# Regrouping the statistics, gates and maxima of the first images, and loads in one piece in the middle

**Profile.** How to read it: one execution, slowest core, us unless ns; L and a number is a source line. 1 busy time by engine, 2 the same in 40 slices (tenths; PEclk the granted TensorE clock), 3 DMA queues, 4 the chain that set the end, 5 groups by cost and what they waited for, 6 DMA issues and landing times.

```text
span 741.2 us, 14400 instructions
## 1 busy us (share of the span) xinstructions
PE 626.5 (85%) x5738; PEld 258.3 (35%) x5738; DVE 688.1 (93%) x555; ACT 572.6 (77%) x700; POOL 571.7 (77%) x420
## 2 busy tenths in 40 slices
PE   1889999999999888888888888888888888888894
PEld 0333333333333333333333333333333333333341
DVE  6899999999999999999999999999999999999955
ACT  6778898888888877878877878878788778788730
POOL 6779888898887888877779777779777788777710
PEclk9999999999999999999999999999999999999998
DMA  9998999999999999999999999999999999999878
GB/s 360 423 349 334 400 422 423 423 430 425 425 431 426 426 430 426 427 429 428 426 426 426 423 426 427 420 423 422 424 429 420 421 416 412 421 424 419 359 288 295
DMA packets 38547, 303.54 MB, mean 410 GB/s; under 512 B 7568, under 2 KB 14032, under 8 KB 14928
## 3 DMA queue, kind: packets, MB, share of 16 engines
q1 hardware_dynamic: 38336, 302.48, 98.2%
q10 hardware_dynamic: 144, 0.13, 0.1%
HBM read 151.60 MB, written 150.99 MB: 408 GB/s over the span
## 4 chain that ended last, share of the span: by engine, by line
DMA 59%; DVE 22%; issue 7%; PE 5%; POOL 3%; SPq 2%; ACT 1%; DVEq 0%; POOLq 0%; ACTq 0%
DMA x_out<-x_sb 55%; DVE x_sb L476 12%; DVE strip_max L437 8%; DMA x_sb<-x_in 4%; POOL sums L285 2%; SPq L219 1%; PE ab_ps L564 1%; PE ab_ps L575 1%; PE c_ps L587 1%; SPq L217 1%; PE ab_ps L547 1%; DVE stats L429 1%; DVE stats L424 1%; PE ab_ps L555 0%; ACT f_sb L373 0%
## 5 line engine op out<-in xcount | busy, mean ns | idle before, releaser
L476 DVE SCALAR_TENSOR_TENSOR x_sb<-c_ps,zbias,x_sb 128x1536 f32<-128x1536 f32 x190 | 342.1, 1801 | 7.3 <-PE c_ps L587 7.3
L437 DVE TENSOR_REDUCE strip_max<-x_sb 128x3 f32<-128x1536 f32 x192 | 332.5, 1735 | 0.3 <-DMA x_sb<-x_in 0.3
L285 POOL TENSOR_TENSOR sums<-sums,x_sb 128x1152 f32<-128x1152 f32 x120 | 317.3, 2644 | 12.9 <-DMA x_sb<-x_in 0.2
L351 ACT ACTIVATE squares<-x_sb,ref 128x2304 bf16<-128x2304 f32 x128 | 282.9, 2210 | 39.7 <-DMA x_sb<-x_in 35.1
L285 POOL TENSOR_TENSOR sums<-x_sb 128x1152 f32<-128x1152 f32 x60 | 159.7, 2662 | 78.2 <-DMA x_sb<-x_in 75.1
L587 PE MATMUL c_ps<-fields,tapw 32*128 32x384 f32 x1520 | 180.3, 531 | 13.1 <-DVE x_sb L476 12.4
L547 PE MATMUL ab_ps<-x_sb,w_fold 128*32 128x480 f32 (+2 forms) x1536 | 157.6, 536 | 27.3 <-ACT fields L385 26.4
L373 ACT ACTIVATE f_sb<-ab_ps,fbias 128x480 f32<-128x480 f32 (+1 forms) x192 | 115.7, 631 | 58.6 <-PE ab_ps L547 55.1
L575 PE MATMUL ab_ps<-s_sb,const_sb 32*128 32x384 f32 x1152 | 137.7, 488 | 12.9 <-ACT s_sb L380 12.9
L564 PE MATMUL ab_ps<-f_sb,stw 128*32 128x392 f32 x1152 | 139.4, 497 | 6.5 <-ACT f_sb L373 6.5
L575 PEld LDWEIGHTS ab_ps<-s_sb,const_sb 32*128 32x128 f32 x1152 | 71.8, 184 | 71.2 <-ACT s_sb L380 34.5
(11 more groups left out here) (49 smaller groups left out, 225.2 us busy)
## 6 DMA issues: line engine op xcount, KB each, us to landing
x_sb<-x_in SPq DMA_DIRECT2D x124, 1152.0 KB, 16.1
x_out<-x_sb SPq DMA_DIRECT2D x60, 2304.0 KB, 21.5
x_out<-x_sb SPq DMA_DIRECT2D x12, 768.0 KB, 4.8
x_sb<-x_in SPq DMA_DIRECT2D x6, 768.0 KB, 8.2
const_sb<-const_in SPq DMA_DIRECT2D x1, 352.5 KB, 10.7
const_sb<-const_in ACTq DMA_DIRECT2D x1, 128.0 KB, 4.8
w_sb<-w_in SPq DMA_DIRECT2D x1, 64.0 KB, 10.7
vec_sb<-vec_in SPq DMA_DIRECT2D x1, 2.5 KB, 11.1
```

What stands on the lines that cost most here:

```text
L285: nc.gpsimd.tensor_tensor(to, quarter(h, 0) if j == 1 else to, quarter(h, j), ALU.add).then_inc(summed, 1)
L351: nc.scalar.activation(squares[:], half(h)[:, j * QPIX:(j + 1) * QPIX], ACT.Square, bias=ref[:, m:m + 1], scale=-1.0, accum_out=stats_of(m ...
L437: nc.vector.tensor_reduce(strip_max[:, p, :], blocks, AX.XY, ALU.max).then_inc(maxed, 1)
L476: nc.vector.scalar_tensor_tensor(part, c_banks(h, g)[:, :, 0:GPIX], zbias[:], part, ALU.add, ALU.add).then_inc(c_added, 1)
```

**Timings so far.**

| what | value |
|---|---|
| time, median of 3 | 742.3 us |
| profiled execution | 743.02 us, its span 741.2 us |
| mean granted TensorE clock | 0.996 |
| VectorE (DVE) busy | 688.1 us, 93% |
| TensorE (PE) busy | 626.5 us, 85% |
| ScalarE (ACT) / GpSimd (POOL) busy | 572.6 / 571.7 us, 77% each |
| add into x, DVE L476 | x190, 1801 ns each |
| strip maximum, DVE L437 | x192, 1735 ns each |
| sum of pixels, POOL L285 | x120 and x60, 2644 and 2662 ns each |
| HBM traffic | 151.60 MB read, 150.99 MB written, 408 GB/s over the span |
| load of a half, in two DMAs of 1152 KB | 16.1 us from issue to landing (median) |
| store of a half, 2304 KB | 21.5 us from issue to landing (median) |

**Computes.**

```python
def gn(v, G=32, eps=1e-5):            # mean and variance over 4 channels x all pixels
    ...
    return ((g - m) / jnp.sqrt(s + eps)).reshape(v.shape)
def conv(x, w1, b1, wk, bk, b_adap, w_fuse, b_fuse):
    f = relu(conv1x1(x, w1, b1))                                     # 128 -> 32 channels
    pooled = x.reshape(N, C, 3, H // 3, 3, W // 3).max(axis=(3, 5))  # 3 x 3 blocks
    g = relu(conv1x1(pooled, w1, b1))                                # the gates
    W_dyn = wk[None, None, :, None, None] * g[:, :, None, :, :] + bk[None, None, :, None, None]
    y = depth_grouped_conv3x3(f, W_dyn) + b_adap                     # one group per image
    return conv1x1(y, w_fuse, b_fuse)                                # 32 -> 128 channels
out = x + conv(gn(x), ...)
```

**Change tried.** In the first two images: the two totals of half 1 are both taken on ScalarE; GpSimd folds the two quarter sums of half 3 before VectorE totals them; the reference pixel of image 1 is taken ahead of image 0's statistics, and the second warm-up block of matmuls (rouse) no longer waits for the statistics' result; image 1's gates are summed and taken behind the third group, in a spare part of another PSUM bank. Strip maxima run two strips later than before in steps 1 to 11, one strip later in steps 12 to 23, and as before afterwards. Loads of the first eight and last four halves stay in two parts, all others become one DMA.

```diff
--- before.py
+++ after.py
@@ -36,6 +36,7 @@
 
 
 UPPER = HROWS // 2
+PARTED = 4
 
 
 GROUPS = 3
@@ -52,6 +53,7 @@
 SUMPIX = HPIX // 4
 AHEAD = 3
 EARLY = 4
+LATE = 12
 
 
 REFS = 3
@@ -113,6 +115,7 @@
         c_ps = ctx.enter_context(nc.psum_tensor("c_ps", [P, 4, BANK], f32))
 
         gate_ps = c_ps[:, 3, 400:400 + TAPS + 1]
+        first_gate_ps = ab_ps[:, 3, 400:400 + TAPS + 1]
         stat_ps = c_ps[:, 3, 416:424]
         ref_ps = c_ps[:, 3, 440:440 + N]
         zb_ps = c_ps[:, 3, 432:433]
@@ -178,16 +181,23 @@
         def loads(h):
             return 16 * (h // SLOTS + (h % SLOTS >= HALVES))
 
+        def in_parts(h):
+            return h < SLOTS or h >= STEPS - PARTED
+
         def here(eng, h, first, last):
 
             if h < HALVES:
                 for j in range(first // 16, (last + 15) // 16):
                     eng.wait_ge(x_first[3 * h + j], 16)
             else:
-                if first < UPPER:
+                if first < UPPER or not in_parts(h):
                     eng.wait_ge(x_loaded[h % SLOTS], loads(h))
-                if last > UPPER:
-                    eng.wait_ge(x_loaded_low[h % SLOTS], loads(h))
+                if last > UPPER and in_parts(h):
+                    eng.wait_ge(x_loaded_low[h % SLOTS], 16 if h < SLOTS else 32)
+
+
+        def gate_of(n):
+            return first_gate_ps if n == 1 else gate_ps
 
 
         def stats_of(m):
@@ -214,10 +224,13 @@
             def load(h):
                 if h >= SLOTS:
                     sp.wait_ge(x_stored[h % SLOTS], stored(h - SLOTS))
-                sp.dma_start(half(h)[:, 0:UPPER * WID], dram(x_d, h)[:, 0:UPPER * WID]
-                             ).then_inc(x_loaded[h % SLOTS], 16)
-                sp.dma_start(half(h)[:, UPPER * WID:HPIX], dram(x_d, h)[:, UPPER * WID:HPIX]
-                             ).then_inc(x_loaded_low[h % SLOTS], 16)
+                if in_parts(h):
+                    sp.dma_start(half(h)[:, 0:UPPER * WID], dram(x_d, h)[:, 0:UPPER * WID]
+                                 ).then_inc(x_loaded[h % SLOTS], 16)
+                    sp.dma_start(half(h)[:, UPPER * WID:HPIX], dram(x_d, h)[:, UPPER * WID:HPIX]
+                                 ).then_inc(x_loaded_low[h % SLOTS], 16)
+                else:
+                    sp.dma_start(half(h), dram(x_d, h)).then_inc(x_loaded[h % SLOTS], 16)
 
             def store(h):
                 sp.wait_ge(c_added, GROUPS * (h + 1))
@@ -264,15 +277,19 @@
                 here(pool, h, 2 * CROWS * j, 2 * CROWS * (j + 1))
                 if h == 2 and j == 0:
                     pool.wait_ge(first_by_dve, 1)
-                if h == 3 and j == 0:
-                    pool.wait_ge(first_by_act, 1)
-                if h == 3 and j == 1:
-                    pool.wait_ge(first_by_dve, 2)
+                if h == 3:
+                    pool.wait_ge(first_by_act, 1 + j)
                 nc.gpsimd.tensor_tensor(sums[h % 2][:, j * SUMPIX:(j + 1) * SUMPIX], quarter(h, 2 * j),
                                         quarter(h, 2 * j + 1), ALU.add).then_inc(summed, 1)
 
+
+            def fold_pair():
+                pool.wait_ge(summed, 2 * EARLY)
+                nc.gpsimd.tensor_tensor(sums[1][:, 0:SUMPIX], sums[1][:, 0:SUMPIX], sums[1][:, SUMPIX:2 * SUMPIX],
+                                        ALU.add).then_inc(summed, 1)
+
             def sums_before(h):
-                return 2 * min(h, EARLY) + 3 * max(h - EARLY, 0)
+                return 2 * EARLY + 1 + 3 * (h - EARLY)
 
             def sum_quarter(h, j):
                 if j == 1:
@@ -324,6 +341,7 @@
             for h in range(HALVES, EARLY):
                 pair(h, 0)
                 pair(h, 1)
+            fold_pair()
             for t in range(1, STEPS):
                 n, k = t // HALVES, t % HALVES
                 ahead = t + AHEAD < STEPS
@@ -352,14 +370,16 @@
                                      bias=ref[:, m:m + 1], scale=-1.0,
                                      accum_out=stats_of(m)[:, 4 + p:5 + p]).then_inc(squared, 1)
 
-            def first_total():
-                act.wait_ge(summed, 3)
-                part = sums[1][:, 0:SUMPIX]
-                nc.scalar.activation(part, part, ACT.Copy, accum_out=stats_of(0)[:, 1:2]).then_inc(first_by_act, 1)
+
+            def first_total(j):
+                act.wait_ge(summed, 3 + j)
+                part = sums[1][:, j * SUMPIX:(j + 1) * SUMPIX]
+                nc.scalar.activation(part, part, ACT.Copy, accum_out=stats_of(0)[:, 1 + j:2 + j]
+                                     ).then_inc(first_by_act, 1)
 
             def total(h):
                 wait(act, totalled, h - HALVES)
-                act.wait_ge(summed, 2 * EARLY + 3 * (h + 1 - EARLY))
+                act.wait_ge(summed, 2 * EARLY + 1 + 3 * (h + 1 - EARLY))
                 part = sums[h % 2][:, 0:SUMPIX]
                 nc.scalar.activation(part, part, ACT.Copy,
                                      accum_out=stats_of(h // HALVES)[:, h % HALVES:h % HALVES + 1]
@@ -389,7 +409,8 @@
             for h in range(HALVES):
                 square(h, 0)
                 square(h, 1)
-            first_total()
+            first_total(0)
+            first_total(1)
             square(2, 0)
             square(2, 1)
             act.wait_ge(f_zeroed, 1)
@@ -418,15 +439,14 @@
                 dve.wait_ge(zb_ready, 1)
 
 
-            def first_total(k):
-                part = sums[0][:] if k == 0 else sums[1][:, SUMPIX:2 * SUMPIX]
-                dve.wait_ge(summed, 2 if k == 0 else 4)
-                nc.vector.tensor_reduce(stats_of(0)[:, 2 * k:2 * k + 1], part, AX.X, ALU.add
-                                        ).then_inc(first_by_dve, 1)
+            def first_total():
+                dve.wait_ge(summed, 2)
+                nc.vector.tensor_reduce(stats_of(0)[:, 0:1], sums[0][:], AX.X, ALU.add).then_inc(first_by_dve, 1)
 
             def second_total(k):
-                dve.wait_ge(summed, 2 * (HALVES + k + 1))
-                nc.vector.tensor_reduce(stats_of(1)[:, k:k + 1], sums[k][:], AX.X, ALU.add).then_inc(totalled, 1)
+                dve.wait_ge(summed, 6 if k == 0 else 2 * EARLY + 1)
+                part = sums[0][:] if k == 0 else sums[1][:, 0:SUMPIX]
+                nc.vector.tensor_reduce(stats_of(1)[:, k:k + 1], part, AX.X, ALU.add).then_inc(totalled, 1)
 
             def strip_maximum(h, j):
                 m, p = h // HALVES, 3 * (h % HALVES) + j
@@ -456,10 +476,10 @@
 
             def take_gates(n):
                 dve.wait_ge(gates_summed, n + 1)
-                nc.vector.scalar_tensor_tensor(fbias[:], gate_ps[:, TAPS:TAPS + 1], -1.0, b1, ALU.mult,
+                nc.vector.scalar_tensor_tensor(fbias[:], gate_of(n)[:, TAPS:TAPS + 1], -1.0, b1, ALU.mult,
                                                ALU.add).then_inc(fbias_ready, 1)
                 dve.wait_ge(fbias_ready, n + 1)
-                g = gate_ps[0:CM, 0:TAPS].rearrange("p (q k) -> p q k", q=1).to_broadcast([CM, CHUNKS, TAPS])
+                g = gate_of(n)[0:CM, 0:TAPS].rearrange("p (q k) -> p q k", q=1).to_broadcast([CM, CHUNKS, TAPS])
                 at = tapsel[:, :].rearrange("p (q k) -> p q k", q=CHUNKS)[:, :, 0:TAPS]
                 nc.vector.tensor_scalar(at, g, fbias[0:CM, :], 0.0, ALU.add, ALU.max
                                         ).then_inc(tapsel_ready, 1)
@@ -475,24 +495,35 @@
                 part = group(h, g)
                 nc.vector.scalar_tensor_tensor(part, c_banks(h, g)[:, :, 0:GPIX], zbias[:], part, ALU.add,
                                                ALU.add).then_inc(c_added, 1)
+
+
+
+            def strips_due(t, g):
+                late = 2 if t < LATE else 1 if t < 2 * LATE else 0
+                return max(3 * EARLY, min(3 * (t + AHEAD) + g - late, 3 * STEPS))
+
+            def strips(t, g):
+                before = strips_due(t, g - 1) if g > 1 else strips_due(t - 1, 3)
+                for s in range(before, strips_due(t, g)):
+                    strip_maximum(s // 3, s % 3)
+                    if s % STRIPS == STRIPS - 1:
+                        pool_maxima(s // STRIPS)
 
             take_ref(0)
             for h in range(HALVES):
                 for j in range(3):
                     strip_maximum(h, j)
             pool_maxima(0)
-            first_total(0)
-            first_total(1)
+            first_total()
             take_zbias()
+            take_ref(1)
             take_stats(0)
-            take_ref(1)
             strip_maximum(2, 0)
             take_gates(0)
             strip_maximum(2, 1)
             strip_maximum(2, 2)
             for t in range(STEPS + 1):
                 n, k = t // HALVES, t % HALVES
-                ahead = t + AHEAD < STEPS
                 if t == 0:
                     for j in range(3):
                         strip_maximum(3, j)
@@ -506,26 +537,23 @@
                 if k == 1 and 1 < n + 1 < N:
                     take_stats(n + 1)
                 add(t - 1, 0)
```

(29 more changed lines are left out.)

**Predicted.** The DMA queues were taken to bound the kernel, full at 422 GB/s from 100 us on. Sum: 742.3 - 3 (first hole) + 3 (hole at store 2) + 1.5 (marginal holes) - 1 (loads) = 742.8 us, range 738.0 to 746.5 us.

**Outcome.** Change in run time: +1.3%.

The changed kernel took 752.43 us (median of six runs, 752.26 to 755.29) against 742.62 us: a ratio of 1.0134 with a 95% interval of 1.0118 to 1.015. It is slower by 9.8 us. The profiled execution has a span of 750.5 us against 741.2 us before.

The account below looks back on a forecast made before the run.

Parts of the forecast that it names:

- I count 1.4 us of VectorE stall for each of five images: Odd steps: gates and third product queue behind an image's last maximum; VectorE's 21.1 us per image becomes 22.5 us.
- marginal holes: DMA after the first images: a 22.5 us cadence just meets its need; about 1 us in text, 1.5 us in sum.
- an earlier first store makes the first hole in the DMA 3 us shorter: First steps: store 0 comes about 3 us earlier, taking 3 us off the first DMA hole.
- a hole at the third store: Store 2: it comes 0.5 us later than before, so the DMA hole moves there, adding 3 us.
- The issue times of the first stores: First steps: store 0 about 3 us earlier, store 1 about 2.5 us earlier, store 2 0.5 us later.
- the reductions: First steps: half of a 5.00 us pair leaves VectorE, less the wait for GpSimd's added fold: 1.1 us.
- the first gates: First steps: they no longer wait for the warm-up matmuls, 0.8 us, overlapping in part.
- most of this lead is lost by step 3: Step 3: it waits for statistics behind GpSimd's sums, so the first stores' lead of about 3 us does not last.
- that chain: Step 3's statistics behind GpSimd's sums: moves only 1 us forward.
- The loads in one piece: Loads: one piece instead of two may give back a microsecond or two by fewer packets; 1 us in the sum.
- The way to the faster side: Odd-step stall hidden, 3 us lead survives into full queues, whole loads raise the rate slightly: 738 us; chance of faster 0.22.
- The slower side: Whole kernel: a slower outcome was given chance 0.12, with the range ending at 746.5 us.

**Why the prediction was wrong.**

I forecast 742.8 us and a range of 738.0 to 746.5 us; the kernel took 752.43 us. The main cause of the loss is the granted clock of TensorE: the late strip maxima leave TensorE idle once per image, its clock then falls to half, and the slow stage behind it makes VectorE, and then the DMA, late. Holding the clock up gives back 1.27 of the 1.34 percent. The wait that starts this was named in the forecast. Its term was sized at less than half, 1.4 us of lost time per image where the cadence shows 3.1 us, and what it left out is the clock.

- **The step that failed: "I count 1.4 us of VectorE stall for each of five images", so that its cadence becomes 22.5 us per image, "just what the DMA needs", with marginal holes of 1.5 us in the sum (and of "about 1 us" in the text ahead of it).** With strip maxima two places late, the last one of an image is made between the second and third add of odd steps, and TensorE holds the gates and the third product until it is there. I counted only that queueing. It also left TensorE idle for 2.1 to 2.4 us, and then its granted clock averaged 0.57 of full speed over the next 4 us in four images, and over 8 us in the fifth. The next convolution took 2.89 to 4.39 us instead of 2.28 us, and VectorE waited again. The cadence was 24.2 us per image, against 21.1 us before and the 22.3 us that the DMA needs for an image. Between 100 and 185 us it moved 379 GB/s instead of 424, which alone is 9.0 us.
- **How this is shown.** With the late maxima alone put into the old kernel it took 755.45 us (1.0166); with the change but no late maxima 743.2 us (0.9994). With late maxima and eight useless matmuls in TensorE's idle time the clock between 100 and 185 us stayed at 1.00, the stall was the 1.4 us that I had counted, the cadence 22.65 us, and the time 743.88 us (1.0007). That is 0.7 us more than without the late maxima, so the queueing that I had priced costs nearly nothing.
- **A second step failed too: that an earlier first store makes the first hole in the DMA 3 us shorter.** The store was issued at 47.52 us for 50.55 us, as forecast. But it took 11.1 us to land for 8.0 us, and the load that waits for it was issued at 58.66 us for 58.59 us. Between 40 and 60 us the DMA moved 318 GB/s for 314, which is worth 0.2 us and not 3 us; with the change but no late maxima it moved 307 GB/s. In the sum this error was cancelled by luck, since I had added the same 3 us back as a hole at the third store; from 60 to 80 us, where that hole lies, the loss was 0.9 us.
- **The issue times of the first stores were nearly right.** The second was to come 2.5 us earlier and came 2.0 us earlier. The third was to be 0.5 us later than before, since step 3 waits for statistics behind GpSimd's sums, and was issued at 73.11 us for 72.22 us. The terms behind them were less so: the reductions gave 0.75 us of the 1.1 us that I counted (the first add of step 1 started at 39.56 us for 40.31 us), and the first gates, which I had 0.8 us earlier, came at 25.96 us for 26.21 us.
- **That most of this lead is lost by step 3 was right.** With all of the change but the late maxima, VectorE's wait for the statistics in step 3 is 1.6 us against 0.3 us. The stores behind it come 1.2 us earlier than in the old kernel, where I had said 1 us for that chain, and the time is that of the old kernel (0.9994, 0.9979 to 1.0009).
- **The loads in one piece** were to give back 1 us; alone they gave 0.21% (interval 0.04 to 0.38%), about 1.5 us.
- **The way to the faster side** that I named, 738 us with the stall hidden, came close in another arrangement: with the gates put behind the third product in these steps, as the change itself does in its first odd step, the kernel took 740.43 us (0.9971, 0.9954 to 0.9988). The slower side I did not price at all: the range ended 3.7 us above the forecast, though the forecast cadence lay on the edge of what the DMA needs, where any further microsecond per image counts in full.

What stays open: why the change without late maxima did no better than the loads alone. Its profile has a full DMA at 402 GB/s between 620 and 660 us, where the kernel with the loads alone has 418. The two intervals (0.9979 to 1.0009, and 0.9962 to 0.9996) overlap, so there may be nothing to explain.

The Trainium skill ("TensorE: Matmul & The Clock Gate", section "What's actually happening") says that the slow clock is the default and that activity releases it. The kernel with the useless matmuls agrees: activity whose results nobody reads kept the convolution at 2.28 us.

**What to carry to other kernels.**

When a producer is moved later, find the first instruction of an in-order engine that waits for it, and what stands behind that instruction. Here one strip late cost nothing (742.63 us) and two strips late cost 10 us. Price an idle of TensorE at its own length, and for the bad case add the stage that then runs at half clock, once for each time it occurs. When a transfer is issued earlier, look at when it lands before you count the gain. And where a cadence is forecast to land just at the limit of another resource, an error in the cadence is not forgiven: the range has to hold it.

**What the runs showed of the hardware.**

In the changed kernel an idle of 2.1 to 2.4 us ahead of the gates, in an otherwise busy TensorE, was followed by a granted clock of 0.50 to 0.63, over windows of 2 us, in each of five cases. With the gates behind the third group the idle ahead of them was 1.03 us, and the clock fell after one of five: the convolution took 2.28 us at 69.92, 91.61, 113.29 and 158.30 us, and 3.91 us at 134.98 us.

The length of one idle does not decide it. Later in the changed kernel TensorE idled for 2.06 us ahead of another matmul, and the clock stayed at 1.00 (timeline, then window):

```profile
180.85 0.37 PE L646 MATMUL c_ps<-wf_sb,tapsel 32*128 32x128 f32 x1 [2.06 <-DVE x_sb L496]
```
```profile
182.00:184.00 2.00, 2.00 (x26) 0.75 (x26) 2.00 (x3) 0.89 (x3) 0.00 (x0) 1.00 0.60 258
```

With the useless matmuls in, it stayed at 1.00 after an idle of 2.19 us at the same place (173.41 us); with the gates behind the third group it fell to 0.50 after one of 2.06 us there (168.42 us). So a short idle is a risk, not a fixed price.

Loads of 2304 KB ran at the same full share of the DMA engines as pairs of 1152 KB, and the kernel with them took 0.2% less time.
